# Five rotating residual buffers, four scratch slots, preparation shared with ScalarE, new instruction lists, and identity multiplications in the fill

**Profile.** How to read it: one execution, slowest core, us unless ns; L and a number is a source line. 1 busy time by engine, 2 the same in 40 slices (tenths; PEclk the granted TensorE clock), 3 DMA queues, 4 the chain that set the end, 5 groups by cost and what they waited for, 6 DMA issues and landing times.

```text
span 820.4 us, 14805 instructions
## 1 busy us (share of the span) xinstructions
PE 679.6 (83%) x5100; PEld 530.1 (65%) x5100; DVE 595.2 (73%) x1429; ACT 477.4 (58%) x961; POOL 354.0 (43%) x537
## 2 busy tenths in 40 slices
PE   3545667788999999999999999899997998888773
PEld 3324545465777778787777777777776776656462
DVE  3977548687888797979797879688888877457120
ACT  0123232646767677777676767677657485755930
POOL 3214202112536464645454645352647253354554
PEclk9667688999999999999999999999999999999976
DMA  6100044716071617171617162506162525350000
GB/s 210 51 0 14 14 71 104 131 19 136 13 140 37 120 41 138 34 138 32 135 37 133 39 136 49 119 26 111 33 111 71 96 61 85 83 118 28 14 13 14
DMA packets 298170, 60.57 MB, mean 74 GB/s; under 512 B 237352, under 2 KB 293616, under 8 KB 298096
## 3 DMA queue, kind: packets, MB, share of 16 engines
q1 hardware_dynamic: 298096, 59.63, 36.0%
HBM read 38.38 MB, written 20.97 MB: 72 GB/s over the span
## 4 chain that ended last, share of the span: by engine, by line
PE 41%; DVE 20%; SPq 14%; DMA 9%; ACT 6%; issue 5%; POOL 5%; POOLq 0%; DVEq 0%; ACTq 0%
SPq L710 9%; PE pA L892 7%; DVE nmax L1545 6%; PE pB L908 5%; PE pA L807 4%; PE pO L960 4%; DMA kT<-qk_scratch 4%; DMA qk_scratch<-qk_part 3%; PE pC L1009 3%; PE pC L1031 3%; SPq L696 2%; PE pS L934 2%; PE pS L984 2%; PE pA L791 2%; DMA xa<-in_x 1%
## 5 line engine op out<-in xcount | busy, mean ns | idle before, releaser
L1545 DVE TENSOR_REDUCE nmax<-pB 128x2 f32<-128x512 f32 x256 | 167.5, 682 | 49.5 <-PE pB L908 48.7
L1160 ACT ACTIVATE pt<-pS 128x512 f32<-128x512 f32 x256 | 149.4, 605 | 84.6 <-PE pS L934 83.3
L908 PE MATMUL pB<-kT,qT 96*128 96x256 bf16 x512 | 93.5, 284 | 30.0 <-DMA kT<-qk_scratch 15.7
L1720 POOL TENSOR_TENSOR hsum<-hsum,hsq 128x512 f32<-128x512 f32 x48 | 63.0, 1312 | 86.3 <-ACT hsq L1200 86.3
L934 PE MATMUL pS<-qT,kT 98*128 98x256 bf16 x512 | 88.5, 277 | 6.8 <-ACT pt L1160 5.4
L1743 POOL TENSOR_TENSOR hid_lo<-hh,hid 128x512 fp32r<-128x512 f32 x64 | 86.1, 1345 | 2.9 <-ACT hh L1210 2.6
L908 PEld LDWEIGHTS pB<-kT,qT 96*128 96x128 bf16 x512 | 40.0, 100 | 60.7 <-DVE nmax L1545 32.7
L1009 PE MATMUL pC<-x3T,w1T 128*128 128x256 f32 x256 | 71.2, 311 | 4.3 <-ACT hr L1188 2.6
L960 PE MATMUL pO<-pt,v_ext 128*32 128x256 f32 x1024 | 71.0, 397 | 3.7 <-ACT pt L1160 3.6
L1009 PE MATMUL pC<-x3T_lo,w1T 128*128 128x256 f32 x256 | 65.4, 289 | 0.0
L934 PEld LDWEIGHTS pS<-qT,kT 98*128 98x128 bf16 x512 | 42.4, 98 | 34.7 <-ACT pt L1160 16.1
(11 more groups left out here) (175 smaller groups left out, 1750.2 us busy)
## 6 DMA issues: line engine op xcount, KB each, us to landing
qk_scratch<-qk_part SPq DMA_DIRECT2D x48, 256.0 KB, 5.1
qT<-qk_scratch SPq DMA_DIRECT2D x96, 128.0 KB, 2.8
kT<-qk_scratch SPq DMA_DIRECT2D x96, 128.0 KB, 2.7
xa<-in_x SPq DMA_DIRECT2D x16, 256.0 KB, 3.8
v_scratch<-qkv SPq DMA_DIRECT2D x16, 256.0 KB, 3.4
v_heads<-v_scratch SPq DMA_DIRECT2D x16, 256.0 KB, 3.1
out_y<-y SPq DMA_DIRECT2D x16, 256.0 KB, 3.0
pt<-in_wfc SPq DMA_DIRECT2D x1, 1024.0 KB, 7.2
```

The lines of the kernel that those rows point to most:

```text
L908: ins = pe.matmul(pB[h % 2][:, s * T:(s + 1) * T], qT[k][0:STACK, u * P:(u + 1) * P], kT[k][0:STACK, h * T:(h + 1) * T], start=True, stop= ...
L1160: act.activation(pt[:, (h // 4) % 2, h % 4].rearrange("p s n -> p (s n)"), pS[h % 2][:], ACT.Exp, scale=HD ** -0.5).then_inc(S["probs"], 1)
L1545: dve.tensor_reduce(nmax[:, h * SIDES:(h + 1) * SIDES], pB[h % 2][:].rearrange("p (s k) -> p s k", s=SIDES), AX.X, ALU.max, negate=True).t ...
L1720: pool.tensor_tensor(hsum[:], hsum[:], hsq[:], ALU.add).then_inc(S["hsum_done"], 1)
```

**Starting point.**

| what | value |
|---|---|
| median of 3 runs | 824.48 us (819.5 to 828.29) |
| profiled execution, its own time | 822.42 us |
| profiled execution, span | 820.4 us |
| TensorE matmul busy | 679.6 us (83%) |
| VectorE busy | 595.2 us (73%) |
| ScalarE busy | 477.4 us (58%) |
| GpSimd busy | 354.0 us (43%) |
| chain that ended last, by engine | TensorE 41%, VectorE 20%, SyncE queue 14%, DMA 9%, ScalarE 6% |

**Task.**

```python
x = L0_attn_x                                    # (16, 256, 256)
x = layernorm(x + L0_attn(x, W_q, W_kv, W_o))    # project, FFT per head, normalize, cumsum over rows, inverse FFT, project
x = layernorm(x + L0_ffn(x, ...))                # 8 experts: gate, argmax, low-rank update of the chosen one
x = layernorm(x + L1_attn(x, W_qkv, W_o))        # 16 heads of 16: softmax(Q K^T / 4) V, project
x = layernorm(x + L1_ffn(x, W_fc, W_proj))       # ternary weights, squared relu, rms norm
```

**Change tried.**

1. `xr`, five residual buffers used in rotation (`i % 5`), replaces `x2`, `xb` and `x3`. Layer three's sum is made in place. ScalarE's copy `b_keep` goes, with its semaphore.
2. The DRAM scratch for Q and K has four slots in place of two, and that for V four in place of one.
3. Of the preparation of weights, the rounding copies (`w_spec`, `w_qkv`, `w_unspec`, `tern_b`) move from VectorE to ScalarE. The start-up loads are reordered and have semaphores of their own, so that the first products wait for two loads and not for five.
4. All lists are new; `DRAIN_TURN` goes from 14 to 13.
5. In `FILL`, TensorE has 33 steps `p_warm_n`, each of `4 * n` products of the 128 by 128 bfloat16 identity with itself, 508 products in all. Their result is not read.

```diff
-        x2 = sb("x2", [P, SIDES, D])
+        xr = [sb(f"xr{k}", [P, SIDES, D]) for k in range(RESID)]
-        xb = [sb(f"xb{k}", [P, SIDES, D]) for k in range(2)]
-        x3 = [sb(f"x3{k}", [P, SIDES, D]) for k in range(2)]
...
-    scratch = nc.dram_tensor("qk_scratch", [2, 3, 2 * T * D], BF16).ap()
-    v_scratch = nc.dram_tensor("v_scratch", [T * D], F32).ap()
+    scratch = nc.dram_tensor("qk_scratch", [SLOTS, 3, 2 * T * D], BF16).ap()
+    v_scratch = nc.dram_tensor("v_scratch", [SLOTS, T * D], F32).ap()
...
-            pe.wait_ge(dft_in, 16 * 5)
             for w in range(2):
+                if w:
+                    pe.wait_ge(wkv_in, 16)
+                else:
+                    pe.wait_ge(dft_in, 16 * 2)
...
+            def p_warm(n):
+
+                pe.wait_ge(unspec_ready, 1)
+                for _ in range(4 * n):
+                    pe.matmul(pC[:, 0:P], identb[:], identb[:], start=True, stop=True)
...
+            def w_qkv_hi(i, k, n):
+                act.wait_ge(w_in, 16 * 12)
+                for half in range(2):
+                    part, hi, _ = qkv_parts(n, half)
+                    act.copy(hi, part).then_inc(qkv_hi, 1)
+
+            def w_cast(i, k, w):
+                act.wait_ge(tern_in, 16 * (w + 1))
+                if w:
+                    act.wait_ge(tern_ready, 1)
+                else:
+                    act.wait_ge(dft_ready, 3)
+                act.copy(tern_b, tern_w).then_inc(tern_used, 1)
...
-            def b_keep(i, k):
-                act.wait_ge(S["x2_done"], nth(i, PER["x2_done"], 2))
-                if has(i, 2):
-                    act.wait_ge(S["wo_read"], before(i, PER["wo_read"], back=2))
-                act.copy(xb[k][:].rearrange("p s n -> p (s n)"), x2[:].rearrange("p s n -> p (s n)")
-                         ).then_inc(S["xb_copied"], 1)
...
-                dve.tensor_tensor(x3[k][:].rearrange("p s n -> p (s n)"), xb[k][:].rearrange("p s n -> p (s n)"),
-                                  pS[0][:], ALU.add).then_inc(S["wo_read"], 1)
+                dve.tensor_tensor(r, r, pS[0][:], ALU.add).then_inc(S["wo_read"], 1)
...
+    "a_xt@0 a_proj_0@0 p_warm_2@2 a_proj_1@0 p_warm_2@4 a_xt@1 w_gate@0 p_warm_21@7 w_turn_0@0 a_proj_0@1 "
+    "p_warm_2@10 a_proj_1@1 p_warm_2@12 a_cum@0 p_warm_15@14 a_prt@0 p_warm_2@16 a_attn@0 w_turn_1@0 "
...
```

More of the change, by code:

```diff
@@ L58 @@
 ROOT_SEED = float(0x5F3759DF)
+RESID = 5
+SLOTS = 4
 def shape_constants():
@@ L98 @@
 ORDER = (
[25 rows of a table removed]
[L127 to L134, removed]
[31 rows of a table added]
 ).split()
-FILL_TURNS, DRAIN_TURN = 8, 14
+FILL_TURNS, DRAIN_TURN = 8, 13
 FILL = (
[105 rows of a table removed]
[106 rows of a table added]
 ).split()
 DRAIN = (
[119 rows of a table removed]
[148 rows of a table added]
     "g_mean@15 g_norm2@15 g_x2t_lo@15 b_max_read_0@14 b_max_read_1@14 b_max_read_2@14 b_max_read_3@14 "
     "b_max_read_4@14 b_max_read_5@14 b_max_read_6@14 b_max_read_7@14 b_max_read_8@14 b_max_read_9@14 "
[34 rows of a table removed]
[33 rows of a table added]
 ).split()
@@ L425 @@
     gate_read=1, attn_read=1, ffn_read=2, x2_done=2,
-    xb_copied=1, gate_step=15, max_hi=1, den_done=2,
+    gate_step=15, max_hi=1, den_done=2,
     max_ready=16, max_read=16, maxt_split=1, maxt_ready=1, maxt_sb=1,
@@ L551, in mega_kernel @@
         g_prod = on[:].rearrange("p s h d -> p (s h d)")[:, 0:CH * GCOLS].rearrange("p (c n) -> p c n", c=CH)
-        w_qkv_in = (x3[0], x3[1], y)
+        w_qkv_in = (xr[3], xr[4], y)
         dfts = qkv[:].rearrange("p n h -> p (n h)")[:, 0:DFT_COLS]
@@ L569, in mega_kernel @@
         dft_in = ctx.enter_context(nc.semaphore("dft_in"))
+        wkv_in = ctx.enter_context(nc.semaphore("wkv_in"))
+        wo_in = ctx.enter_context(nc.semaphore("wo_in"))
+        cst_in = ctx.enter_context(nc.semaphore("cst_in"))
         w_in = ctx.enter_context(nc.semaphore("w_in"))
@@ L573, in mega_kernel @@
         prep_dve = ctx.enter_context(nc.semaphore("prep_dve"))
+        spec_hi = ctx.enter_context(nc.semaphore("spec_hi"))
+        qkv_hi = ctx.enter_context(nc.semaphore("qkv_hi"))
+        unspec_ready = ctx.enter_context(nc.semaphore("unspec_ready"))
         dft_ready = ctx.enter_context(nc.semaphore("dft_ready"))
@@ L633, in mega_kernel, with spectra_parts, qkv_parts @@
         vals = qkv[:, 2 * ROWS:].rearrange("p n h -> p (n h)")
+        def spectra_parts(w, k):
+            src = pB[w][:, k * D:(k + 1) * D].rearrange("p (c n) -> p c n", c=2)
+            hi, lo = (v[:, k].rearrange("p (c q n) -> p c q n", c=2, q=2)[:, :, w] for v in (w_spec, w_spec_lo))
+            return src, hi, lo
+        def qkv_parts(n, half):
+            src = w_qkv_in[n][:].rearrange("p c (j s d) -> p s c d j", s=2, d=HD)[:, half]
+            cols = slice((2 * n + half) * P, (2 * n + half + 1) * P)
+            hi, lo = (v[:, :, cols].rearrange("p c (d j) -> p c d j", d=HD) for v in (w_qkv, w_qkv_lo))
+            return src, hi, lo
         block = ctx.enter_context(nc.Block())
@@ L639, in _ @@
         def _(sp):
-            for dst, src in (
-                (cst[:], const[:, 0:CONST_COLS]), (dfts, const[:, CONST_COLS:]),
-                (raw[:, 0], wq.rearrange("(c p) n -> p c n", p=P)),
-                (raw[:, 1], wkv.rearrange("(c p) n -> p c n", p=P)),
-                (raw[:, 2], woT.rearrange("(c p) n -> p c n", p=P)),
-            ):
-                sp.dma_start(dst, src).then_inc(dft_in, 16)
+            sp.dma_start(dfts, const[:, CONST_COLS:]).then_inc(dft_in, 16)
+            sp.dma_start(raw[:, 0], wq.rearrange("(c p) n -> p c n", p=P)).then_inc(dft_in, 16)
+            sp.dma_start(raw[:, 1], wkv.rearrange("(c p) n -> p c n", p=P)).then_inc(wkv_in, 16)
+            sp.dma_start(cst[:], const[:, 0:CONST_COLS]).then_inc(cst_in, 16)
+            sp.dma_start(raw[:, 2], woT.rearrange("(c p) n -> p c n", p=P)).then_inc(wo_in, 16)
             def w_load(i, k):
@@ L686, in g_out @@
                     apart(sp)
-                    if has(i, 2):
-                        sp.wait_ge(S["qk_in"], before(i, PER["qk_in"], back=2))
+                    if has(i, SLOTS):
+                        sp.wait_ge(S["qk_in"], before(i, PER["qk_in"], back=SLOTS))
                     apart(sp)
@@ L695, in g_out @@
                     apart(sp)
-                sp.dma_start(scratch[k, n].rearrange("(u p n) -> p u n", p=P, n=2 * HD),
+                sp.dma_start(scratch[i % SLOTS, n].rearrange("(u p n) -> p u n", p=P, n=2 * HD),
                              flat2(qk_part[n]).rearrange("p (u n) -> p u n", n=2 * HD)).then_inc(S[PART_OUT[n]], 16)
@@ L710, in g_in @@
                             sp.dma_start(dst[r:STACK:PARTS, :].rearrange("d (h n) -> d h n", h=HEADS),
-                                         scratch[k, n].rearrange("(w h d n) -> w d h n", w=2, h=HEADS, d=HD)[w]
+                                         scratch[i % SLOTS, n].rearrange("(w h d n) -> w d h n", w=2, h=HEADS, d=HD)[w]
                                          ).then_inc(S["qk_in"], 16)
@@ L716, in g_v_out @@
                 apart(sp)
-                if has(i):
-                    sp.wait_ge(S["v_in"], before(i, PER["v_in"]))
+                if has(i, SLOTS):
+                    sp.wait_ge(S["v_in"], before(i, PER["v_in"], back=SLOTS))
                 apart(sp)
-                sp.dma_start(v_scratch.rearrange("(h p n) -> p h n", p=P, n=2 * HD),
+                sp.dma_start(v_scratch[i % SLOTS].rearrange("(h p n) -> p h n", p=P, n=2 * HD),
                              vals.rearrange("p (h n) -> p h n", n=2 * HD)).then_inc(S["v_out"], 16)
@@ L728, in g_v_in @@
                 apart(sp)
-                sp.dma_start(v_heads[:], v_scratch.rearrange("(a p n) -> p a n", p=P, n=T)).then_inc(S["v_in"], 16)
+                sp.dma_start(v_heads[:], v_scratch[i % SLOTS].rearrange("(a p n) -> p a n", p=P, n=T)).then_inc(S["v_in"], 16)
             def b_rows(i, k):
@@ L756, in _ @@
         def _(pe):
-            pe.wait_ge(dft_in, 16 * 5)
             for w in range(2):
+                if w:
+                    pe.wait_ge(wkv_in, 16)
+                else:
+                    pe.wait_ge(dft_in, 16 * 2)
                 for kc in range(CH):
                     for c in range(CH):
-                        ins = pe.matmul(pA[w][:, kc * D:(kc + 1) * D], raw[:, w, c, kc * P:(kc + 1) * P],
+                        ins = pe.matmul(pB[w][:, kc * D:(kc + 1) * D], raw[:, w, c, kc * P:(kc + 1) * P],
                                         dft[:, c, :], start=(c == 0), stop=(c == CH - 1))
-            ins.then_inc(dft_ready, 1)
+                ins.then_inc(dft_ready, 1)
+            pe.wait_ge(wo_in, 16)
             for m in range(CH):
@@ L795, in a_xt @@
             def a_xt(i, k):
+                if i == 0:
+                    pe.wait_ge(cst_in, 16)
                 pe.wait_ge(S["x_in"], nth(i, PER["x_in"], 16))
@@ L813, in a_proj @@
                 else:
+                    if i == 0:
```

(77 more changed lines are left out.)

**Predicted.** TensorE was taken to set the pace in the middle at full clock, and waits between VectorE and TensorE in the fill. Terms of 8, 5, 1 and 4 us sum to 18, so 824.5 becomes about 806 us, range 790 to 823.

**Outcome.** The kernel now needs 4.0% less time.

The changed kernel took 790.0 us (median of 4 runs, 787.0 to 795.99), the kernel before 822.99 us (median of 4, 819.5 to 828.29). The ratio is 0.9603, with a 95% interval of 0.9524 to 0.9682: about 33 us, or 4%, faster. The four executions of the changed kernel spread over 9 us, so a difference of three or four microseconds between such medians doesn't show. A ratio is taken from executions in the chip's fast state alone and need not be the quotient of the medians given.

A forecast was written before the change was run, and what follows sets the result against it.

The forecast's parts named there:

- the rotating list: In the rotating turns: the new list costs half a microsecond a batch, named as part of the way to a slower kernel.
- Identity products: In the fill, 40 to 120 us: they fill TensorE's idle time and should hold its clock at 2.4 GHz; 8 us.
- possible gain of 14 us: From 40 to 120 us: TensorE's 48.7 busy us would be some 34.5 at full clock, so up to 14 us.
- Rounding copies off VectorE: On VectorE's part of the chain: six QKV copies, 2.7 us, and two ternary copies of 1.24 us each leave; 5 us.
- Earlier first products: At the start: TensorE's first products come earlier, which gives perhaps 1 us.
- Deeper scratch and free residual buffers: From 600 to 700 us, TensorE idle 11.4 us: they take waits off transfers and off VectorE; 4 us.
- The strongest way to the other side: Identity products delay real steps, the rotating list costs time, fill loses some 10 us: about 835 us; slower by over 1%, 0.13.

**Why the prediction was right in its direction and wrong in its reasons.**

The forecast was 806 us, 18 us less than before, with 790 to 823 as its range; the kernel took 790.0 us, 33 less, on the range's lower edge. The direction was right, and so was the finding that TensorE was slow and idle in the fill while it set the pace in the middle. The terms were not: 13 of the 18 us were put down to two changes that left nothing to be seen at the end, and the largest cause had no term. That the time still fell into the range is luck.

**The main cause is the order of the instruction lists.** Putting the old order of the fill back into the changed kernel (both without identity products) cost 11.5 us, 801.32 against 789.8. Putting the old order of the drain back cost 11.0 us, 801.01 against 790.0. The other way round, the new drain order alone, with the second slot for V that it needs, made the kernel before 16 us faster, 811.09 against 827.15 (6 to 20 us by the 95% interval). The two reversals in the changed kernel make 22.5 of the 33 us, if they add up. The chip isn't the reason: on the one that ran the old drain, the changed kernel took 789.8 us without its identity products and 785.96 with two scratch slots in place of four; on the one that ran the old fill, it took 790.02 us with the rounding copies back on VectorE. The forecast gave the lists no term for a gain; it named only the rotating list, as a risk of half a microsecond a batch.

**Identity products, counted at 8 us for filling TensorE's idle time and holding its clock: nothing to be seen at the end.** The clock was read rightly: from 40 to 120 us it was 0.94 and 0.95 with the products, 0.76 and 0.71 without. But the kernel without them took 789.8 us. With ranges of 784.5 to 793.17 and 787.0 to 795.99, 8 us would have shown; three or four would not. The step that failed was to share the busy time's possible gain of 14 us between engines by feel: the fill as a whole gained 3.7 us from the products (first output at 233.1 us and not at 236.8), and that was gone by the last output (784.8 against 785.0). Without them TensorE was idle for 15.2 of the 40 us from 40 us on, 6.3 of these in one wait for VectorE.

**Rounding copies off VectorE, counted at 5 us: nothing to be seen at the end.** The size on VectorE was right, 30.39 us busy in the first 40 us with the copies back, 25.56 without; with them back the kernel took 790.02 us. TensorE was 3.5 us later in the fill and in the middle, but two microseconds later in the last profiled product and not at all in the median, as far as medians of four executions can show. The step that failed was to carry a gain at the start of the chain straight to the end of the kernel.

**Earlier first products, counted at about 1 us: 2.1 us on the spot, unknown at the end.** TensorE starts its first products at 5.21 us and not at 7.31. No run takes this alone back. The profiled start of the changed kernel:

```profile
5.21 6.28 PE L811 MATMUL pB<-qkv,prep_in 128*128 128x256 f32 x16 [5.21 <-DMA prep_in<-in_wq]
...
14.10 0.63 PE L847 MATMUL pA<-cst,xa 128*128 128x128 f32 x4 [0.89 <-DMA xa<-in_x]
```

and that of the kernel before:

```profile
7.31 5.43 PE L762 MATMUL pA<-qkv,prep_in 128*128 128x256 f32 x16 [7.31 <-DMA prep_in<-in_woT]
...
20.72 1.06 PE L791 MATMUL pA<-cst,xa 128*128 128x128 f32 x4
```

The first transposition comes 6.6 us earlier. The kernel with the old fill order, but with the new start-up loads and the copies on ScalarE, still did the first tenth of TensorE's work in 160.7 us, against 167.0 in the kernel before. (TensorE's work is the sum over its real products, each counted with its median duration.)

**Deeper scratch and free residual buffers, counted at 4 us for taking waits off the transfers and VectorE: nothing for the scratch; the drain gained 16.8 us, most of it by its order.** With two slots in place of four the kernel took 785.96 us, no slower. The residual buffers were not taken back alone. The idle time from 600 to 700 us was rightly seen as something to be had. The stretch from 60 to 90% of TensorE's work took 217.5 us before, 202.0 with the new drain order in the kernel before, 200.7 in the changed kernel and 210.4 there with the old order back.

What the order changes is idle time, but not one wait alone. From about 64 to 90% of the work, the kernel before took 192 us with 21.3 idle, the changed kernel 176 with 13.3 idle, and the changed kernel with the old drain order 185 with 19.1 idle. The wait for keys that were still on their way through DRAM was 7.8 us in the kernel before and 1.7 there with the new order, but 3.1 and 4.0 in the changed kernel with the new and the old order. The other half of the 16 us between 192 and 176 is busy time, at a granted clock of 0.99 and not 0.96. That half is not shown to be the order's: with the old order back the clock was 1.00.

**The strongest way to the other side, 835 us,** didn't come. It had the identity products delay the real steps and the rotating list cost half a microsecond a batch; its 835 us counts 10 us for the fill alone and leaves the half microsecond out. The identity products neither delayed nor helped to be seen, and no loss shows in the rotating turns: the stretch from 20 to 60% of TensorE's work took 262.1 us before and 262.4 after.

What stays open: the remaining 10 of 33 us. They may lie in the first loads, the small leads of copies and identity products, the residual buffers or the joint effect of both lists. No run put the rotating list or the residual buffers alone back. With the old drain order the changed kernel still drained 7 us faster than the kernel before (210.4 against 217.5 us), with the clock at 1.00 and not 0.96; why is not shown. Nor did a run find which exchanged steps of the lists do the work.

**What to carry to other kernels.**

In a kernel whose engines take their steps in a fixed order, cost a new list as a change of its own, above all where the pipeline fills and empties: see what TensorE waits for there, and what a neighbouring batch could do in that time. In this fill a clock of 0.94 in place of 0.76 moved the last output by 0.2 us, in a stretch where TensorE, without the products, was idle for 15.2 of 40 us. So before spending products on keeping the clock up, look at whether TensorE's busy time in that stretch lies on the chain without gaps. A gain of 3 to 4 us early in the chain is not yet a gain at the end: follow it through the last output.

**What was not expected of the hardware.**

Twelve QKV products took 1.42 us where the identity products had kept the clock up and 2.90 us where they had not, so the filling works as a device for the clock. That the last output comes within 0.2 us all the same was the surprise.

In the drain the clock did not go by the idle time alone. TensorE was idle for 21.3 of 192 us at a clock of 0.96 in the kernel before, and for 19.1 of 185 us at a clock of 1.00 in the changed kernel with the old drain order. These are single profiled executions.
